# State space prologue: the second projection runs tile by tile between the tiles of the input projection

## The chip, the cores and the metric

The kernel runs on one core of a Trainium2 chip, as one program. The metric is the device time of one execution in microseconds (us). A core has five engines that run their own instruction queues and meet only at semaphores: TensorE (PE, with its weight loads shown apart as PEld), VectorE (DVE), ScalarE (ACT), GpSimd (POOL) and SyncE (SP), which here issues the DMA transfers of this stage. Matrix products go from SBUF into PSUM, which has eight banks, each 128 partitions by 512 fp32 numbers; in the code `ps[:, n, :]` is bank n.

## The reference

The program is a two-layer decoder over x of shape (4, 512, 512): a time mix, cross attention and a ternary feed-forward part in the first layer; a state space (Mamba) mixer, attention with a context and a mixture of experts in the second. Only the state space mixer is touched. For one of the four batches, with L = 512 tokens, 512 inputs, 1024 channels, 16 states and a rank of 128, it is:

```python
proj = jnp.einsum('blh,eh->bel', x, Win)
hs, gate = (proj[:, :DI], proj[:, DI:])
hs = jax.lax.conv_general_dilated(hs, Wconv, ..., padding=[(K - 1, 0)], feature_group_count=DI)
hs = _silu(hs + bconv[None, :, None])
ssm_p = jnp.einsum('bdl,pd->blp', hs, Wx)
dt_in, Bm, Cm = (ssm_p[..., :R], ssm_p[..., R:R + N], ssm_p[..., R + N:])
dt = jax.nn.softplus(jnp.einsum('blr,dr->bld', dt_in, Wdt) + bdt)
...   # scan over the tokens: h = exp(A dt) h + dt B hs; y = sum over the states of h C
y = (y + hs * D) * _silu(gate)
out = jnp.einsum('bdl,hd->blh', y, Wout)
```

## The kernel before

The mixer is the function `mamba`. Channels lie on partitions, in DC = 8 tiles of 128, and tokens on the free axis. The four batches (B = 4) follow one another in Python loops written out for each engine; the order on each engine is the order of the code, and there is no planner. One batch has three parts.

**The prologue.** On TensorE `in_projection` (lines 1334 to 1343) makes the eight tiles of hs: tile c takes four fp32 products (one for each of HC = 4 blocks of inputs) of 512 columns into bank 2 + c % 6, and then counts up `hs_psum`. The trace shows each fp32 product as two weight loads and two MATMUL rows. It waits for its piece of Win (`w_in_in`) and, from tile 6 on, for the convolution that frees its bank (`conv_done`). VectorE convolves each tile from PSUM into SBUF with one multiply (line 1463) and three multiply-adds (line 1466), and ScalarE applies SiLU (line 1293) and counts up `hs_ready`. When all eight tiles are ready, TensorE makes the second projection (lines 1363 to 1370, the products at line 1368): eight accumulating products with 32 weight columns (B and C together) into bank 2, and then eight with 128 weight columns (the input of dt) into bank 3. ScalarE copies each result out (line 1297), first the 32 rows of B and C into `bc`, then `dt_in`. From `bc`, SP writes 64 KB to DRAM (line 1190) and reads it back in eight transfers of 1 MB each (line 1194), which spread each row of B and C over all 128 partitions (`bcs`).

**The step size.** TensorE multiplies `dt_in` by Wdt in eight products (line 1374, banks 6 and 7), ScalarE moves them (line 1300) and runs Abs, Exp and Ln over 2 x 2048 columns each, and VectorE joins them (line 1475).

**The scan.** There are NU = 64 units (eight channel tiles, eight pairs of states). GpSimd makes dt B hs, ScalarE makes the decays into banks 2 to 5, VectorE scans, VectorE or GpSimd multiplies by C, and TensorE sums over the states with an identity (line 1400) into bank d % 2, that is, banks 0 and 1: the y banks. The same two banks also carry the gate half of the input projection (line 1350), the output projection of the batch before (line 1357), and the transposes ahead of the next batch's prologue (line 151). In the prologue nothing uses them.

Of the kernel before, what the change touches and what calls it, by code (L numbers as in the profile page):

```python
# [1074 lines left out]
DI, NS, RK, KC = 1024, 16, 128, 4  # L1075
DC = DI // P
# [19 lines left out]
def mamba(nc, ps, ident, eps, x_in, x_out, dram):  # L1096


    with ExitStack() as ctx:
# [6 lines left out]
        w_x = st.sb("w_x", [P, DC, RK + 2 * NS])  # L1106
# [5 lines left out]
        hs = st.sb("hs", [P, DC, T])  # L1112
# [6 lines left out]
        dt_in, bc = u[:, 0, :], u[0:2 * NS, 1, :]  # L1119
# [164 lines left out]
        @block.scalar  # L1284
        def _(act):
            act.wait_ge(col_in, 17)
            act.activation(neg_a[:, :, :], col[:, :, KC + 3:], ACT.Exp).then_inc(a_exp, 1)
            ln.scalar_sd(act, 0)
            ln.scalar_move(act, 0)
            for b in range(B):  # L1290
                for c in range(DC):
                    act.wait_ge(conv_done, 1 + DC * b + c + 1)
                    act.activation(hs[:, c, :], hs[:, c, :], ACT.Silu, bias=bconv[:, c:c + 1]).then_inc(hs_ready, 1)
                act.wait_ge(scanned, 1 + NU * b)
                for k, (src, dst) in enumerate(((ps[0:2 * NS, 2, :], bc), (ps[:, 3, :], dt_in))):
                    act.wait_ge(ssm_psum, 1 + 2 * b + k + 1)
                    act.activation(dst, src, ACT.Copy).then_inc(ssm_moved, 1)
                for d in range(DC):
                    act.wait_ge(dt_psum, 1 + DC * b + d + 1)
                    act.activation(dt[:, d, :], ps[:, 6 + d % 2, :], ACT.Identity, bias=bdt[:, d:d + 1]).then_inc(dt_z, 1)  # L1300
                for g in range(2):
                    act.wait_ge(dt_z, 1 + DC * b + 4 * (g + 1))
                    act.activation(soft[g], dt[:, 4 * g:4 * g + 4, :], ACT.Abs).then_inc(dt_abs, 1)
                for g in range(2):
                    act.wait_ge(dt_abs, 1 + 2 * b + g + 1)
                    act.activation(soft[g], soft[g], ACT.Exp, scale=-1.0).then_inc(dt_e, 1)
                for g in range(2):
                    act.wait_ge(dt_e, 1 + 2 * b + g + 1)
                    act.activation(soft[g], soft[g], ACT.Ln, bias=1.0).then_inc(dt_log, 1)
                act.wait_ge(da_cleared, 1 + b + 1)  # L1310
                act.wait_ge(a_ready, 2)
                for k in range(NU):
                    d, j = k // PU, k % PU
                    act.wait_ge(dt_ready, 1 + 2 * b + d // 4 + 1)
                    act.wait_ge(scanned, 1 + NU * b + max(k - 1, 0))
                    for i in range(2):
                        last = act.activation(da(k)[:, i, 1:], dt[:, d, 1:], ACT.Exp,  # L1317
                                              scale=neg_a[:, d, 2 * j + i:2 * j + i + 1])
                    last.then_inc(da_ready, 1)
                    if j == 5:  # L1320
                        act.wait_ge(gate_psum, 1 + DC * b + d + 1)
                        act.activation(gate(b, d), ps[:, (d + 1) % 2, :], ACT.Copy).then_inc(gate_moved, 1)
                    if d == 6 and j == 2 and b + 1 < B:
                        ln.scalar_sd(act, b + 1)
                for g in range(2):
                    act.wait_ge(gate_moved, 1 + DC * b + DC)
                    act.activation(gate(b, 4 * g, 4), gate(b, 4 * g, 4), ACT.Silu).then_inc(gate_ready, 1)
                if b + 1 < B:
                    ln.scalar_move(act, b + 1)

        @block.tensor
        def _(pe):

            def in_projection(b):
                pe.wait_ge(ln.xT_ready, 1 + HC * b + HC)
                for c in range(DC):
                    s, n = piece(b, c)
                    pe.wait_ge(w_in_in[s], n)
                    pe.wait_ge(conv_done, 1 + DC * b + max(c - 5, 0))
                    for h in range(HC):  # L1340
                        last = pe.matmul(ps[:, 2 + c % 6, :], w_in[:, s, h, :], xT[:, h, :],
                                         start=(h == 0), stop=(h == HC - 1))
                    last.then_inc(hs_psum, 1)

            def gate_products(b, d, hh):
                s, n = piece(b, DC + d)
                if hh[0] == 0:
                    pe.wait_ge(w_in_in[s], n)
                for h in hh:
                    last = pe.matmul(ps[:, (d + 1) % 2, :], w_in[:, s, h, :], xT[:, h, :],  # L1350
                                     start=(h == 0), stop=(h == HC - 1))
                if hh[-1] == HC - 1:
                    last.then_inc(gate_psum, 1)

            def out_products(b, i, bank, dd):
                for d in dd:
                    last = pe.matmul(ps[:, bank, :], gate(b, d)[:, 0, i * P:(i + 1) * P], w_out[:, d, :],
                                     start=(d == 0), stop=(d == DC - 1))
                if dd[-1] == DC - 1:
                    last.then_inc(o_ready, 1)  # L1360

            def batch(b):
                in_projection(b)
                pe.wait_ge(hs_ready, 1 + DC * b + DC)
                pe.wait_ge(w_x_in, 33)
                for k, (lo, hi) in enumerate(((RK, RK + 2 * NS), (0, RK))):
                    for c in range(DC):
                        last = pe.matmul(ps[0:hi - lo, 2 + k, :], w_x[:, c, lo:hi], hs[:, c, :],
                                         start=(c == 0), stop=(c == DC - 1))
                    last.then_inc(ssm_psum, 1)  # L1370
                pe.wait_ge(ssm_moved, 1 + 2 * b + 2)
                for d in range(DC):
                    pe.wait_ge(dt_z, 1 + DC * b + max(d - 1, 0))
                    pe.matmul(ps[:, 6 + d % 2, :], w_dt[:, d * P:(d + 1) * P], dt_in,
                              start=True, stop=True).then_inc(dt_psum, 1)
                pe.wait_ge(w_out_in, 17)
                for d in range(DC):
                    pe.wait_ge(gate_moved, 1 + DC * b + d)
                    if b and 1 <= d <= TT:
                        pe.wait_ge(added, 1 + TT * (b - 1) + d)  # L1380
                    for j in range(PU):
                        if j == 2:
                            pe.wait_ge(y_read, 1 + DC * b + d)
                            gate_products(b, d, (0, 1))
                        if j == 3:
                            gate_products(b, d, (2, 3))
                        if b and d < TT and j == 5:
                            pe.wait_ge(gate_moved, 1 + DC * b + d + 1)
                            pe.wait_ge(yg_p, 1 + b)
                            pe.wait_ge(yg_v, 1 + b)  # L1390
                            out_products(b - 1, d, (d + 1) % 2, range(0, 4))
                        if b and d < TT and j == 6:
                            out_products(b - 1, d, (d + 1) % 2, range(4, 8))
                        k = PU * d + j
                        if j in POOL_UNITS:
                            pe.wait_ge(weighted_p, 1 + NP * DC * b + weighted_before(k + 1, True))
                        else:
                            pe.wait_ge(weighted_v, 1 + NV * DC * b + weighted_before(k + 1, False))
                        for i in range(2):
                            last = pe.matmul(ps[:, d % 2, :], ident, slot(k)[:, i, :],  # L1400
                                             start=(j == 0 and i == 0), stop=(j == PU - 1 and i == 1))
                        last.then_inc(summed, 1)

            ln.tensor(pe, 0)
            for b in range(B):
                batch(b)
                if b + 1 < B:
                    pe.wait_ge(y_read, 1 + DC * b + DC)
                    ln.tensor(pe, b + 1)
            pe.wait_ge(yg_p, 1 + B)  # L1410
            pe.wait_ge(yg_v, 1 + B)
            for i in range(TT):
                out_products(B - 1, i, 4 + i, range(DC))
# [1326 lines left out]
```

## Time and profile before

| What | Value |
|---|---|
| Median of three runs | 5252.91 us (5252.09 to 5256.65) |
| The profiled execution | 5256.97 us |
| Its span, first to last instruction | 5255.2 us |
| Its mean granted TensorE clock | 0.92 of full speed |
| PE busy over the span | 4272.6 us (81%) |
| DVE, ACT, POOL busy | 2896.8, 1872.0, 1567.4 us |

The page divides the span into 40 slices; the state space mixer lies in the ninth to the eighteenth (about 1040 to 2300 us). In a timeline row, the first number is the start in us from the beginning of the span, the second the length of what is merged into the row, then come engine, line and operation, the tiles written and read, and `x` with the number of instructions; what stands in brackets is the idle time of that engine before the row and what ended it. A row of busy time by stretch gives the stretch, its length, then for each of PE, PEld, DVE, ACT and POOL its busy us and (x) its instructions, then the granted TensorE clock, the DMA engines' busy share and GB/s. A granted clock of 1.00 is TensorE's level of 2.4 GHz, 0.50 its level of 1.2 GHz, and a value between them is a mixture over the stretch.

### The profile page before, as it was taken

What the parts mean: (1) busy time and instruction counts of PE and PEld (TensorE: products, weight loads), DVE (VectorE), ACT (ScalarE), POOL (GpSimd) and SP (SyncE); (2) the same over time, 40 slices, a digit from 0 to 9 for tenths busy, and PEclk for the clock granted to TensorE, in tenths of its full rate; (3) what the DMA queues carried; (4) which work ended last, traced back from release to release, by engine and by line L of the source; (5) the groups of instructions that cost most, each with busy time, mean ns of one, the idle gap of its engine ahead of it and who ended that gap; (6) DMA issues with size and microseconds to landing.
All of it is one profiled execution on the core that took longest, in us unless ns stands there. A gap on an engine that the chain in (4) does not pass through costs nothing. (4 is left out here: it accounts for less than half of the span.)

```text
span 5255.2 us, 51242 instructions
## 1 busy us (share of the span) xinstructions
PE 4272.6 (81%) x13839; PEld 2169.4 (41%) x13854; DVE 2896.8 (55%) x4189; ACT 1872.0 (36%) x3146; POOL 1567.4 (30%) x1192
## 2 busy tenths in 40 slices
PE   7997434367687676869998998999994689999996
PEld 3443212122233222324554554554553455555553
DVE  7782388559588595856535545545544832222222
ACT  3432255434333434324534533543541012222221
POOL 0100000049396683940000000000000456555563
PEclk9998767689898898989999999999996799999998
DMA  2113401120200202011000000000003068888866
GB/s 97 49 55 130 154 8 40 65 98 10 94 22 22 91 12 89 14 72 71 1 33 25 1 33 25 1 33 16 1 1 145 1 152 197 201 200 199 195 133 161
DMA packets 202705, 386.97 MB, mean 74 GB/s; under 512 B 13856, under 2 KB 82080, under 8 KB 195744
## 3 DMA queue, kind: packets, MB, share of 16 engines
q1 hardware_dynamic: 159520, 284.13, 16.0%
q0 software_dynamic: 43008, 100.69, 9.9%
q8 instruction: 86, 1.41, 0.1%
q14 instruction: 91, 0.75, 0.0%
HBM read 287.25 MB, written 97.52 MB: 73 GB/s over the span
## 5 line engine op out<-in xcount | busy, mean ns | idle before, releaser
L1400 PE MATMUL ps<-mb_ring,ident 128*128 128x512 f32 x1024 | 521.9, 646 | 301.8 <-POOL mb_ring L1266 215.5
L2058 POOL TENSOR_SCALAR rt_at_row<-rt_count,rt_slot_row 128x128 f32<-128x128 f32 x128 | 83.1, 667 | 1848.8 <-DVE rt_entry L2326 1847.4
L1257 POOL TENSOR_TENSOR mb_ring<-mb_u,mb_bcs 128x2048 f32<-128x2048 f32 x128 | 578.2, 4525 | 47.9 <-PE ps L1400 46.8
L2581 PE MATMUL ps<-sp_w_gu,sp_xgT 128*128 x1536 | 529.9, 488 | 4.5 <-issue 1.6
L1317 ACT ACTIVATE ps<-mb_dt,mb_neg_a 128x511 f32<-128x511 f32 x512 | 329.3, 681 | 386.8 <-DVE ps L1431 309.3
L1400 PEld LDWEIGHTS ps<-mb_ring,ident 128*128 128x128 f32 x1024 | 195.9, 202 | 617.8 <-issue 346.9
L1654 ACT ACTIVATE ca_prob<-ps,ca_ntop,ca_q_scale 128x640 f32<-128x640 f32 (+3 forms) x256 | 267.4, 1045 | 417.9 <-DVE ca_ntop L1864 336.3
L1777 PE MATMUL ps<-ca_pT,ca_v 128*128 128x512 f32 (+3 forms) x1024 | 410.9, 525 | 0.6 <-ACT ca_pT L1665 0.5
L1431 DVE TENSOR_TENSOR_SCAN ps<-ps,mb_ring 128x1024 f32<-128x1024 f32 x160 | 367.1, 2294 | 48.5 <-ACT ps L1317 37.2
L2599 PE MATMUL ps<-sp_w_d,sp_hidT 96*128 x768 | 361.2, 593 | 0.0
L2510 POOL DMA_INDIRECT out_rows<-sp_y,sp_out_idx x192 | 308.1, 1605 | 175.6 <-POOL sp_out_idx L2504 160.4
L2631 DVE TENSOR_TENSOR sp_hid<-ps,sp_act_g 128x192 f32<-128x192 f32 x192 | 68.6, 357 | 503.8 <-ACT sp_act_g L2541 503.8
L2581 PEld LDWEIGHTS ps<-sp_w_gu,sp_xgT 128*128 128x128 f32 x1536 | 277.9, 191 | 159.8 <-issue 7.9
L1860 DVE TENSOR_REDUCE ca_top<-ps 128x1 f32<-128x640 f32 (+3 forms) x256 | 261.2, 1020 | 79.4 <-PE ps L1757 79.3
L2623 DVE TENSOR_SCALAR sp_y<-ps,ex_slot_share 128x512 f32<-128x512 f32 x192 | 144.1, 751 | 258.6 <-PE ps L2599 224.6
L2532 ACT ACTIVATE sp_xgT<-ps 128x512 f32<-128x512 f32 x192 | 114.6, 597 | 473.0 <-PE ps L2570 472.8
L1752 PE MATMUL ps<-ca_kT,ca_qT 128*128 128x512 f32 x512 | 263.5, 596 | 3.9 <-ACT ca_kT L1646 3.9
L1735 PE MATMUL ps<-ca_wq,ca_xT 128*128 128x512 f32 x512 | 234.9, 604 | 14.0 <-issue 11.7
L1767 PE MATMUL ps<-ident,ca_prob 128*128 128x128 f32 x1664 | 224.9, 273 | 23.9 <-DVE ca_prob L1873 23.9
L1767 PEld LDWEIGHTS ps<-ident,ca_prob 128*128 128x128 f32 x1664 | 194.4, 141 | 114.4 <-issue 84.0
L2499 POOL DMA_INDIRECT sp_xg<-xn_rows,sp_idx x192 | 193.6, 1009 | 155.1 <-POOL sp_idx L2495 146.9
L1665 ACT ACTIVATE ca_pT<-ps 128x512 f32<-128x512 f32 (+3 forms) x512 | 233.8, 511 | 3.7 <-PE ps L1767 3.7
(400 smaller groups left out, 7327.8 us busy)
## 6 DMA issues: line engine op xcount, KB each, us to landing
sp_w_gu<-in_guT SPq DMA_DIRECT2D x64, 768.0 KB, 6.7
mb_bcs<-bc_rows SPq DMA_DIRECT2D x32, 1024.0 KB, 11.5
sp_w_d<-in_downT SPq DMA_DIRECT2D x64, 384.0 KB, 8.6
mb_w_in<-in_WinT SPq DMA_DIRECT2D x64, 256.0 KB, 2.7
ctx_kv<-tm_kv SPq DMA_DIRECT2D x32, 256.0 KB, 2.1
sp_parts<-out_rows SPq DMA_DIRECT2D x8, 1024.0 KB, 7.4
tm_x_rows<-in_x SPq DMA_DIRECT2D x4, 1024.0 KB, 5.4
tm_ctxT<-in_ctxT SPq DMA_DIRECT2D x4, 1024.0 KB, 5.9
```

The costliest lines, as they stand in the source:

```text
L1257: pool.tensor_tensor(ring[:, s:s + 2, :, :].rearrange("p s n t -> p (s n) t"), u[:, d % 2, :].rearrange("p (a t) -> p a t", a=1).to_broadc ...
L1317: last = act.activation(da(k)[:, i, 1:], dt[:, d, 1:], ACT.Exp, scale=neg_a[:, d, 2 * j + i:2 * j + i + 1])
L1400: last = pe.matmul(ps[:, d % 2, :], ident, slot(k)[:, i, :], start=(j == 0 and i == 0), stop=(j == PU - 1 and i == 1))
L1431: dve.tensor_tensor_scan(h, da(k).rearrange("p n t -> p (n t)"), db, 0.0, ALU.mult, ALU.add).then_inc(scanned, 1)
L1654: act.activation(prob[:, k % 2, 0:w], ps[:, 2 * (k % 2):2 * (k % 2) + 2, :].rearrange("p a n -> p (a n)")[:, 0:w], ACT.Exp, bias=ntop[:, k ...
L1752: pe.matmul(ps[:, 2 * (k % 2), :], q, kT[:, h // HG, 0:MEM], start=True, stop=True)
L1767: last = pe.transpose(ps[:, 4 + half, a * P:(a + 1) * P], prob[:, k % 2, m * P:(m + 1) * P], ident)
L1777: last = pe.matmul(ps[:, 6 + h % 2, s0:T], v[:, m, h // HG * DH:(h // HG + 1) * DH], pT[h % 2][:, m, s0:T], start=(m == 0), stop=(m == KT ...
L1860: own.inc(dve.tensor_reduce(top[:, k % 2:k % 2 + 1], ps[:, 2 * (k % 2):2 * (k % 2) + 2, :].rearrange("p a n -> p (a n)")[:, 0:w], AX.X, AL ...
L2510: pool.indirect_dma_start(out_rows[s % ACCS], bass.IndirectOffsetOnAxis(ap=out_idx[s][:, 0:1], axis=0), y[s][:, :], None, compute_op=ALU.a ...
L2581: last = pe.matmul(ps[:, 2 + s % 2, 0:2 * FI], xgT[:, s % 2, c, :], w_gu[:, w * HC + c, :], start=(c == 0), stop=(c == HC - 1))
L2599: last = pe.matmul(ps[:, 6 + s % 2, :], hidT[:, s % 2, a, :], w_d[:, w * 2 + a, :], start=(a == 0), stop=(a == 1))
```

## The change

TensorE's second projection no longer stands behind the eight tiles. A new function `x_products(b, c)` makes both products of channel tile c (32 columns, then 128), and `in_projection` calls it for tile c - 2 behind each tile c from 2 on, and for tiles 6 and 7 at the end. Each call waits for SiLU of its own tile instead of one wait for all eight; the wait for Wx and Wdt moves ahead of the first call. The two sums now grow over the whole prologue, in banks 0 and 1 instead of 2 and 3, and ScalarE's two copies read from there. Nothing else is changed.

```diff
-                for k, (src, dst) in enumerate(((ps[0:2 * NS, 2, :], bc), (ps[:, 3, :], dt_in))):
+                for k, (src, dst) in enumerate(((ps[0:2 * NS, 0, :], bc), (ps[:, 1, :], dt_in))):
...
                     last.then_inc(hs_psum, 1)
+                    if c >= 2:
+                        x_products(b, c - 2)
+                for c in (DC - 2, DC - 1):
+                    x_products(b, c)
+
+            def x_products(b, c):
+                if c == 0:
+                    pe.wait_ge(w_x_in, 33)
+                pe.wait_ge(hs_ready, 1 + DC * b + c + 1)
+                for k, (lo, hi) in enumerate(((RK, RK + 2 * NS), (0, RK))):
+                    last = pe.matmul(ps[0:hi - lo, k, :], w_x[:, c, lo:hi], hs[:, c, :],
+                                     start=(c == 0), stop=(c == DC - 1))
+                    if c == DC - 1:
+                        last.then_inc(ssm_psum, 1)
...
             def batch(b):
                 in_projection(b)
-                pe.wait_ge(hs_ready, 1 + DC * b + DC)
-                pe.wait_ge(w_x_in, 33)
-                for k, (lo, hi) in enumerate(((RK, RK + 2 * NS), (0, RK))):
-                    for c in range(DC):
-                        last = pe.matmul(ps[0:hi - lo, 2 + k, :], w_x[:, c, lo:hi], hs[:, c, :],
-                                         start=(c == 0), stop=(c == DC - 1))
-                    last.then_inc(ssm_psum, 1)
                 pe.wait_ge(ssm_moved, 1 + 2 * b + 2)
```

## Rows read from the trace of the kernel before

**Rows 1.** Busy time by stretch: whole mixer, then prologue and scan of batch 0.

```profile
1039.00:2300.00 1261.00, 924.43 (x1985) 368.27 (x1986) 951.46 (x661) 494.98 (x693) 853.75 (x260) 0.91 0.14 51
1050.40:1099.60 49.20, 44.58 (x96) 17.16 (x96) 23.96 (x32) 8.20 (x11) 0.00 (x0) 0.93 0.29 99
```

**Rows 2.** Timeline: TensorE's projections and ScalarE's copies, batch 0.

```profile
1050.40 27.73 PE L1341 MATMUL ps<-mb_xT,mb_w_in 128*128 128x512 f32 x64 [0.69 <-ACT mb_xT L142]
1082.08 16.85 PE L1368 MATMUL ps<-mb_hs,mb_w_x 128*32 128x512 f32 x32 [3.95 <-ACT mb_hs L1293]
1091.97 0.59 ACT L1297 ACTIVATE mb_u<-ps 32x512 f32<-32x512 f32 x1 [9.94 <-PE ps L1368]
1098.97 0.60 ACT L1297 ACTIVATE mb_u<-ps 128x512 f32<-128x512 f32 x1 [6.41 <-PE ps L1368]
```

**Rows 3.** Timeline: input projection and copy of dt_in, batches 1, 2 and 3.

```profile
1357.09 27.73 PE L1341 MATMUL ps<-mb_xT,mb_w_in 128*128 128x512 f32 x64 [0.69 <-ACT mb_xT L142]
...
1405.91 0.60 ACT L1297 ACTIVATE mb_u<-ps 128x512 f32<-128x512 f32 x1 [6.42 <-PE ps L1368]
...
1676.94 27.73 PE L1341 MATMUL ps<-mb_xT,mb_w_in 128*128 128x512 f32 x64 [0.69 <-ACT mb_xT L142]
...
1724.47 0.60 ACT L1297 ACTIVATE mb_u<-ps 128x512 f32<-128x512 f32 x1 [6.42 <-PE ps L1368]
...
1992.81 27.73 PE L1341 MATMUL ps<-mb_xT,mb_w_in 128*128 128x512 f32 x64 [0.69 <-ACT mb_xT L142]
...
2041.22 0.60 ACT L1297 ACTIVATE mb_u<-ps 128x512 f32<-128x512 f32 x1 [6.42 <-PE ps L1368]
```

**Rows 4.** Timeline: convolution and SiLU of the last tile, batch 0.

```profile
1078.17 0.75 DVE L1463 TENSOR_SCALAR mb_hs<-ps,mb_col 128x512 f32<-128x512 f32 x1 [0.33 <-PE ps L1341]
1078.96 2.32 DVE L1466 SCALAR_TENSOR_TENSOR mb_hs<-ps,mb_col,mb_hs 128x511 f32<-128x511 f32 x3
1081.31 0.72 ACT L1293 ACTIVATE mb_hs<-mb_hs,mb_col 128x512 f32<-128x512 f32 x1 [2.71 <-DVE mb_hs L1466]
```

**Rows 5.** Waits in the mixer: total us, times, longest us.

```profile
PE ps L1368 <- ACT mb_hs L1293: 15.8, 4, 4.0
```

**Rows 6.** Busy time and granted clock by stretch inside batch 0's prologue.

```profile
1050.40:1077.90 27.50, 27.50 (x64) 12.07 (x64) 20.96 (x28) 5.60 (x8) 0.00 (x0) 1.00 0.32 100
...
1082.10:1087.60 5.50, 5.50 (x7) 1.23 (x8) 0.00 (x0) 0.00 (x0) 0.00 (x0) 0.50 0.00 0
1087.60:1091.70 4.10, 4.10 (x10) 0.88 (x8) 0.00 (x0) 0.00 (x0) 0.00 (x0) 1.00 0.00 0
```

**Rows 7.** Timeline of weight loads where 32 columns turn to 128, batch 0.

```profile
1090.85 0.11 PEld L1368 LDWEIGHTS ps<-mb_hs,mb_w_x 128*32 128x32 f32 x1 [0.32 <-issue]
1091.80 0.30 PEld L1368 LDWEIGHTS ps<-mb_hs,mb_w_x 128*128 128x128 f32 x2 [0.84 <-issue]
1092.33 0.19 PEld L1368 LDWEIGHTS ps<-mb_hs,mb_w_x 128*128 128x128 f32 x1 [0.24 <-issue]
```

**Rows 8.** Weight loads in cross attention: 128 rows, 1 row, 128 rows.

```profile
441.88 0.19 PEld L588 LDWEIGHTS ps<-ma_memory,ma_probT 128*128 128x128 f32 x1 [0.24 <-issue]
442.83 0.29 PEld L568 LDWEIGHTS ps<-ma_neg,ma_one_row 1*128 1x128 f32 x2 [0.76 <-issue]
443.88 0.30 PEld L570 LDWEIGHTS ps<-ma_memoryT,ma_xT 128*128 128x128 f32 x2 [0.76 <-issue]
444.42 0.19 PEld L570 LDWEIGHTS ps<-ma_memoryT,ma_xT 128*128 128x128 f32 x1 [0.24 <-issue]
```

**Rows 9.** Timeline: issue of the eight spreads, and their first users, batch 0.

```profile
1094.23 4.67 SPq L1194 DMA_DIRECT2D mb_bcs<-bc_rows  x8
...
1124.55 1.27 POOL L1248 TENSOR_TENSOR mb_u<-mb_dt,mb_hs 128x512 f32<-128x512 f32 x1 [125.69 <-DVE mb_dt L1475]
...
1130.58 2.29 DVE L1431 TENSOR_TENSOR_SCAN mb_ring<-ps,mb_ring 128x1024 f32<-128x1024 f32 x1 [6.17 <-POOL mb_ring L1257]
```

**Rows 10.** The spread tile in batch 0: time from issue to landing.

```profile
DMA to landing us min/median/max: 4.2/11.2/17.5
```

## The prediction

> **What bounds the kernel now.** I read the busy time by stretch first. Over the whole mixer no engine is full: VectorE is busy 951 of 1261 us, TensorE 924, GpSimd 854 [rows 1]. A share over stages with different limits says nothing about an edit in one of them, so I read the stretch that is edited. In batch 0 it runs from the first product of the input projection at 1050.40 to the start of the copy of `dt_in` at 1098.97, 48.57 us. In it GpSimd does nothing, ScalarE is busy 8 us, VectorE 24, TensorE 44.6 [rows 1, 2]. Nothing of the batch before is left to do meanwhile, and the step size, the scan and so the next batch all start from that copy. The prologue is therefore on the path of the end, four times, and whatever it loses or wins passes through one for one, unless a transfer that also starts here comes late.
>
> The timeline shows its pieces [rows 2]. TensorE makes the eight tiles in one stretch of 27.73 us, stands for 3.95 us, and makes the second projection in 16.85 us. The waits say the same for all four batches: 15.8 us in 4 times, for SiLU [rows 5]. What lies in that gap is the last tile's way through the other engines: from the end of the last product's turn (1082.08 less the gap, and less about 0.17 by which a product's record outlasts its turn, so 1077.96) to the next product at 1082.08 are 4.12 us, of which the convolution takes 0.75 + 2.32 and SiLU 0.72 [rows 4].
>
> The second projection is also slower than it need be. At a granted clock of 1.00 a product row has a turn of 0.429 us: a narrow weight load of 0.11 us stands 0.32 behind the one before it, so 0.43 from start to start [rows 7], and 64 rows take 27.73 us (64 turns are 27.46; the first adds 0.10 for a weight load that nothing hides, and the last outlasts its turn by 0.17) [rows 2]. After the gap the clock stands at 0.50, and only 7 rows fit in 5.5 us [rows 6]. From 1082.08 to the copy of B and C at 1091.97, less 0.20 (the 0.17 and 0.04 to the copy), the first 16 rows take 9.69 us; 16 turns are 6.86, the uncovered first load 0.10: about 2.7 us go to the low clock.
>
> **The change part by part.** *Products.* The count stays at 64 + 32 rows: 96 x 0.429 = 41.18 us, and 0.10 for the first load. What changes is their order.
>
> *Removed: the gap and the slow start.* The second projection of tiles 0 to 5 lies between tiles of the first, where TensorE has work. Only the last tile can still wait. TensorE ends input tile 7 after 64 turns and five pairs (tiles 0 to 4); then come the pairs of tiles 5 and 6, and tile 7 is ready 4.12 us behind the end of its input product. VectorE needs 3.4 us for a tile and gets one every 5.5 us or so, hence it starts on tile 7 at once.
>
> *Added: changes between 32 and 128 weight columns.* Before, a batch had two, and the first lay in the gap. Now each of the eight pairs has one into 32 columns and one back, 16 in all. Trace: where 32 columns turn to 128, the next load comes 0.95 us behind the last instead of 0.43; from the load at 1090.85 to the one at 1092.33 are three steps (the row with x2 holds two loads), 1.48 us instead of 1.29, so 0.19 us are lost [rows 7]. The way back, from 128 to 32, is nowhere in the trace at work without a gap. The nearest rows change the number of weight rows instead, to 1 and back: from 441.88 to 444.42 are five steps, 2.54 us instead of 2.15, for two changes: 0.195 each, in and out alike [rows 8]. I take 0.195 for both ways. Below I go to 0, if the narrow load (0.11 instead of 0.19) and the alternation of banks hid it all; above to 0.35, if a change waited for the whole record of a product (0.59) and then for a whole load (0.19) before the next could start, less the turn of 0.43. Below zero has no reason: no product becomes shorter. The sum is 16 x 0.195 = 3.12 us.
>
> Here the Trainium skill speaks against the change: its page "TensorEngine Tiling (Array Packing)", section Key Properties, says that changing the tiling mode, and not just the tile, drains the engine. The trace agrees, with the 0.19 us above; read as a full drain, the rule is the rival with 0.35 below.
>
> *Added: seven more waits for `hs_ready`, one wait moved.* All but the last find their count long reached: tile 0 is ready some 7.7 us into the prologue and first used at 10.4. Input tiles already have two such waits each, and 64 rows lie at one cadence through them [rows 2], so I cost them at 0. Queued behind each is the rest of TensorE's prologue and nothing else. Wx and Wdt were issued before the prologue; their wait is passed at 1060.8 instead of 1082, and if they were late, tile 3 would show it.
>
> *Last wait.* Input tile 7 ends at 0.10 + 27.46 + 5 x (4 x 0.429 + 0.39) = 38.09 us. The pairs of 5 and 6 end at 42.30. Tile 7 is ready at 38.09 + 4.12 = 42.21. The wait is just gone, with 0.09 us to spare.
>
> *Sum.* 0.10 + 41.18 + 3.12 = 44.40 us of turns; the copy of `dt_in` starts 0.20 behind, at 44.60. Against 48.57 this saves 3.97 in batch 0, which is 4.12 (gap) + 2.7 (clock) less 15 x 0.195 = 2.9 more changes. The other batches stood at 48.82, 47.53 and 48.41 us [rows 3]; together 193.33. After: 4 x 44.60 = 178.40. The saving is **14.9 us**.
>
> *Moved: B and C come later.* Their last product now stands second to last and no longer halfway: the copy starts about 1.0 us before that of `dt_in`, at 43.6 us instead of 41.57, 2.0 later. With it the store and the eight spreads of SP, and on SP's queue all that is behind them. The spreads are issued by 1098.9 and land at most 17.5 us later, so by 1116.4 [rows 9, 10], and by 1118.4 after. VectorE waits for all of them ahead of its first scan, at 1130.58, which will be at 1126.6; GpSimd needs the first pair, at 1124.55 less 4.0. So 8 us of cover remain, and the price is 0. The pieces of Win are freed later as well, as each tile now takes 5.5 us instead of 3.4, but nobody needs the gate pieces before the scan.
>
> *Banks.* Banks 0 and 1 have been read out before a prologue starts, since TensorE waits for the last transposes to be moved, and y needs them only in the scan. VectorE reads other banks meanwhile. Price 0.
>
> *The rest.* Step size and scan keep their instructions. But the scan has scatter of its own: from the copy of `dt_in` to the next input projection are 271.03 us in batch 1 and 268.34 in batch 2 [rows 3], with the same work. A shift in time can win or lose some of these 2.7 us per batch. I take 0 and widen the range by 5 us on either side.
>
> The profiled execution took 5256.97 us, with 5255.2 of span; its forecast is 5242.1. The median of the runs lies 4.1 lower: 5252.91 - 14.9 = **5238.0**. A measurement of this kernel can tell about 0.2%, 10.5 us, from no change.
>
> **The rivals.**
>
> *Changes cost nothing.* For it: the narrow loads are short. Against it: the 0.19 us in this very stage. Input tile 7 would end at 36.14, be ready at 40.26, so that TensorE waits 0.7 us there, and the copy would start at 42.18: 24.6 us saved, 5228.3. Chance 0.10.
>
> *Changes drain in full.* 16 x 0.35 = 5.6, the copy at 47.08, 188.3 for four, 5.0 saved: 5247.9, within 0.2%. For it: that the way from 128 to 32 was never seen. Against it: rows 8, where both ways cost alike. Chance 0.12.
>
> *The gain is not passed on.* The spreads or the scan take it back; for this the landings would have to come 8 us later than before. Then 5252.9, chance 0.07.
>
> *Slower: the clock falls in the mixed stretch.* A third of the rows now come with gaps at the changes, and half of these use 32 columns. If TensorE were granted 0.50 from tile 2 on, 80 rows would take 0.43 more each: 34.4 us per batch, the copy at 79, in all 122.7 us more than now, 5375.6. It decides from nine rows per batch at the low level (9 x 0.43 = 3.9, the saving of one batch). For it: the low level stands in each of the four prologues. Against it: it came there after a gap of 4 us, and the engine rose back to 1.00 while nothing but 32-column products ran, at 1087.6 [rows 6]; a loss of 0.2 us is a small part of each 2.1. Chance 0.07.
>
> **How the numbers follow.** The forecast has the remaining 0.64. Its own range is 5233 to 5243, from the scatter of the scan; a small part of it, some 0.05, lies within 0.2% (above 5242.4). Faster: 0.59 + 0.10 + 0.05 of the full drain (with a price between 0.2 and 0.35) = 0.74. Same: 0.05 + 0.07 + 0.06 = 0.18. Slower: 0.07 and a little of the third rival, 0.08. The range goes from the first rival's time to the second's, 5228 to 5249.
>
> **What would show it.** The rows of the second projection should start about 10.4 us behind the first product and end at 44.6, with a clock of 1.00 throughout; a wait of line 1368's successor for SiLU of at most 0.3 us; weight loads 0.95 us apart at every change; the copy of B and C at 43.6 and of `dt_in` at 44.6; the first scan some 4 us earlier after batch 0's start and still released by GpSimd. I am wrong if a clock of 0.50 stands in the prologue, if the way from 128 to 32 costs other than 0.2, or if the scan is longer by more than 3 us per batch.

## The result and the profile after

The changed kernel took 5238.98 us in the median of six runs (5232.57 to 5244.35), the kernel before 5253.59 us in six runs (5250.68 to 5257.45). The ratio is 0.9971, with a 95% interval of 0.9958 to 0.9984. So it is faster, by 14.6 us between the medians. The two profiled executions took 5256.97 and 5240.82 us.

A timeline of the changed kernel, batch 0. It answers to [rows 2]; first the begin of TensorE's stretch, then its end and the two copies, then the first scan, which answers to [rows 9].

```profile
1050.18 10.57 PE L1341 MATMUL ps<-mb_xT,mb_w_in 128*128 128x512 f32 x24 [0.69 <-ACT mb_xT L142]
...
1088.00 6.17 PE L1354 MATMUL ps<-mb_hs,mb_w_x 128*32 128x512 f32 x12
...
1093.21 0.59 ACT L1297 ACTIVATE mb_u<-ps 32x512 f32<-32x512 f32 x1 [1.24 <-PE ps L1354]
1094.20 0.60 ACT L1297 ACTIVATE mb_u<-ps 128x512 f32<-128x512 f32 x1 [0.40 <-PE ps L1354]
...
1125.81 2.29 DVE L1438 TENSOR_TENSOR_SCAN mb_ring<-ps,mb_ring 128x1024 f32<-128x1024 f32 x1 [6.17 <-POOL mb_ring L1257]
```

The first product starts at 1050.18, and no bracket with idle time stands before any later row of TensorE's two projections. The 12 rows at 1088.00 are the pairs of tiles 5, 6 and 7 in one piece. The copy of `dt_in` starts 44.02 us behind the first product, against 48.57 before. The scan follows 31.61 us behind the copy, in both kernels.

Busy time and granted clock of the changed kernel over the four prologues, from the first product to the copy of `dt_in`; the columns are those of [rows 6].

```profile
1050.20:1094.20 44.00, 43.97 (x96) 15.53 (x96) 23.97 (x32) 7.59 (x10) 0.00 (x0) 1.00 0.21 66
1353.70:1397.70 44.00, 43.97 (x96) 15.53 (x96) 23.98 (x32) 6.36 (x9) 0.00 (x0) 1.00 0.16 48
1667.20:1711.20 44.00, 43.96 (x96) 15.55 (x96) 23.97 (x32) 6.36 (x9) 0.00 (x0) 1.00 0.16 48
1980.70:2024.70 44.00, 43.98 (x96) 15.56 (x96) 23.98 (x32) 6.36 (x9) 0.00 (x0) 1.00 0.16 48
```

TensorE is busy 43.97 of 44 us, with a clock of 1.00 in all four; the low level of [rows 6] is gone. Before, the prologues had differed by up to 1.3 us; now they are alike. What differed was how long the low level lay on the second projection: 5.5, 6.0, 3.4 and 5.2 us in the four batches. At half the clock that is an estimated loss of some 10 us in all.

Where the time came from, worked out from the marks of the two traces (first product of each batch, copy of `dt_in`, end of the last scan):

| Part | Before | After | Difference |
|---|---|---|---|
| First products to copies of dt_in, four batches | 193.33 us | 176.10 us | -17.2 us |
| Copies of dt_in to the next batch's first product, or the end of the last scan | 1049.3 us | 1049.7 us | +0.4 us |
| Ahead of the mixer's first product | 1050.40 us | 1050.18 us | -0.2 us |
| Behind the last scan | 2962.1 us | 2962.7 us | +0.6 us |

The prologues give 17.2 us and nearly all of it reaches the end: the span fell by 16.5 us.

Last, what a change of weight columns costs, in the weight loads around the pair of tile 4 in the changed kernel, behind input tile 6. They answer to [rows 7]; `x2` again means two loads in one row.

```profile
1081.59 0.19 PEld L1341 LDWEIGHTS ps<-mb_xT,mb_w_in 128*128 128x128 f32 x1 [0.24 <-issue]
1082.53 0.14 PEld L1354 LDWEIGHTS ps<-mb_hs,mb_w_x 128*32 128x32 f32 x2 [0.76 <-issue]
...
1083.51 0.30 PEld L1354 LDWEIGHTS ps<-mb_hs,mb_w_x 128*128 128x128 f32 x2 [0.84 <-issue]
...
1084.05 0.19 PEld L1341 LDWEIGHTS ps<-mb_xT,mb_w_in 128*128 128x128 f32 x1 [0.24 <-issue]
```

From 1081.59 to 1084.05 are five steps, 2.46 us instead of 2.15: 0.31 us for both changes. The products' starts in the trace split it. At each change the next product starts 0.523 us after the last instead of 0.429, so 0.094 us are lost. The weight load of that product's successor then could not be hidden either; it adds 0.024 us if the columns are 32, and 0.105 us if they are 128. Into 32 columns a change costs 0.118 us, back to 128 it costs 0.198.

### The profile page after: what moved, and what is told of

Its sections match the earlier page's. It is cut to its first block and busy times, and to the rows that moved or that the text cites. A ratio compares the mean times of both kernels' runs of the same rounds, so it can differ in the third digit from the quotient of the medians.

```text
span 5238.7 us, 51256 instructions
## 1 busy us (share of the span) xinstructions
PE 4279.5 (82%) x13853; PEld 2166.4 (41%) x13854; DVE 2899.0 (55%) x4189; ACT 1873.4 (36%) x3146; POOL 1567.1 (30%) x1192
```

## The experiments

All marks in this section count from the first product of the batch's input projection, as above. They hardly vary: the four batches of one kernel differ by 0.01 us wherever the clock stays at 1.00. Times of whole executions vary far more, by some 10 us, so that a single one says little. The ratios of this section are to fifteen runs of the kernel before that were made beside these kernels, with a median of 5259.02 us, 5.4 us above that of the first six.

**Changes of columns taken away.** B and C now take 128 weight columns; the 96 extra sums are dt's and not read.

```diff
-                pe.wait_ge(w_x_in, 33)
-                for k, (lo, hi) in enumerate(((RK, RK + 2 * NS), (0, RK))):
+                pe.wait_ge(w_x_in, 49)
+                for k, (lo, hi) in enumerate(((0, RK), (2 * NS, 2 * NS + RK))):
...
+            wx_rows = dram["WxT"].rearrange("(c p) e -> p c e", p=P)
-            sp.dma_start(w_x[:, :, :], dram["WxT"].rearrange(...)).then_inc(w_x_in, 16)
+            sp.dma_start(w_x[:, :, 0:2 * NS], wx_rows[:, :, RK:RK + 2 * NS]).then_inc(w_x_in, 16)
+            sp.dma_start(w_x[:, :, 2 * NS:], wx_rows[:, :, 0:RK]).then_inc(w_x_in, 16)
```

> The changed kernel, but the product for B and C takes 128 weight columns instead of 32 (its own 32 and 96 of dt's, whose sums are not read), so that all products of the prologue have 128 columns. The tile of Wx is loaded by two transfers, B and C first. The count of product rows stays at 96 per batch. Theory A (a change of weight columns costs 0.118 us into 32 and 0.198 us back, by the trace of the changed kernel, 2.53 us per batch): the five pairs ahead of the end of input tile 7 take 1.72 us each, TensorE then waits some 0.65 us for tile 7, and dt_in is copied at 42.2 us instead of 44.03, 1.85 us less per batch, 7.4 us in all. Theory B (the extra 0.1 us around the second projection come from the alternation of banks, or from the waits ahead of it, not from the columns): dt_in is still copied at 44.0 us and weight loads still stand 0.95 us apart; no gain. Theory C (what costs is the exposed load alone, and a wide load costs more than the narrow one): 44.6 us or later.

Measured: `dt_in` is copied at 42.29 us in all four batches. 5236.16 us in the median of four runs, ratio to the kernel before 0.9956 (0.9941 to 0.9972). That interval overlaps the changed kernel's, so whole times do not tell the two apart; the marks do. The timeline of TensorE at the end of its stretch, batch 0 (L1356 is the second projection):

```profile
1084.31 3.60 PE L1356 MATMUL ps<-mb_hs,mb_w_x 128*128 128x512 f32 x8
1088.42 1.98 PE L1356 MATMUL ps<-mb_hs,mb_w_x 128*128 128x512 f32 x4 [0.52 <-ACT mb_hs L1295]
```

Eight rows from 1084.31 to the end of the last one's turn at 1087.74 (the record's end less 0.17) are 3.43 us, with nothing lost, though banks alternate and the waits are there. It is the columns that cost. And TensorE now does wait for tile 7: 0.52 us in the bracket, 0.68 from the end of the turn; about 0.65 was expected. Theory A holds, at 42.29 against 42.2.

**Half as many changes.** Two tiles at a time.

```diff
-                    if c >= 2:
-                        x_products(b, c - 2)
-                for c in (DC - 2, DC - 1):
-                    x_products(b, c)
+                    if c >= 3 and c % 2:
+                        x_products(b, c - 3)
+                x_products(b, DC - 2)
...
+                    for e in (c, c + 1):
+                        if k == 0:
+                            pe.wait_ge(hs_ready, 1 + DC * b + e + 1)
```

> The changed kernel with the second projection taken two tiles at a time: behind input tiles 3, 5 and 7 stand the products of tiles 0 and 1, 2 and 3, 4 and 5, and at the end those of 6 and 7, in each group both with 32 columns first and then both with 128. The rows are the same 96 per batch, the changes of weight columns are 8 instead of 16. Theory A (the price hangs on the change itself, 0.158 us in the mean of both ways): 8 x 0.158 = 1.27 us less, dt_in copied at 42.8 us instead of 44.03. Theory B (the price hangs on each 32-column product, or each tile, whatever stands beside it): 44.0 us.

Measured: `dt_in` at 42.76 us in all four batches, 1.27 us sooner than in the changed kernel, which is 0.159 us for each of the eight changes saved. The price hangs on the change. One profiled execution, 5237.73 us.

**The banks alone.** The kernel before, its order kept.

```diff
-                for k, (src, dst) in enumerate(((ps[0:2 * NS, 2, :], bc), (ps[:, 3, :], dt_in))):
+                for k, (src, dst) in enumerate(((ps[0:2 * NS, 0, :], bc), (ps[:, 1, :], dt_in))):
...
-                        last = pe.matmul(ps[0:hi - lo, 2 + k, :], w_x[:, c, lo:hi], hs[:, c, :],
+                        last = pe.matmul(ps[0:hi - lo, k, :], w_x[:, c, lo:hi], hs[:, c, :],
```

> The kernel before, with its second projection behind all eight tiles as it was, but into banks 0 and 1 instead of 2 and 3: the change of banks alone. Theory A (banks have no price): dt_in is copied 48.4 to 48.8 us behind the first product in batches 0, 1 and 3, and 47.5 to 48.8 in batch 2, the first scan 31.6 us behind that, time within 0.1% of before. Theory B (leaving banks 2 and 3 helps the decays or the cleared columns that use them next): the first scan comes sooner than 31.6 us behind the copy.

Measured: `dt_in` at 48.55, 48.76, 47.54 and 48.37 us (before 48.57, 48.82, 47.53 and 48.40), the first scan 31.6 us behind. One execution of 5257.31 us. The banks have no price here.

**The gap filled.** The kernel before, with work nobody reads in the place of the gap.

```diff
                 in_projection(b)
+                for _ in range(4):
+                    pe.matmul(ps[:, 0, :], ident, xT[:, 0, :], start=True, stop=True)
                 pe.wait_ge(hs_ready, 1 + DC * b + DC)
```

> The kernel before, with four more fp32 products (identity by the first block of xT, eight rows of 0.43 us, into bank 0, not read by anyone) between the last input tile and the wait for SiLU, so that TensorE works through most of the 4.1 us gap. Theory A (the gap itself makes the clock fall, and the fall costs 1.7 to 3.0 us per batch): the granted clock stays at 1.00, the second projection still starts at 31.7 us, its first 16 rows take 6.9 us instead of up to 9.7, dt_in is copied at 45.9 us in each batch, 9.9 us in all are saved and the time is 0.19% below before. Theory B (the clock falls for another reason, such as the columns in use or the length of the stretch): a clock of 0.50 stands in the prologue again and dt_in is copied at 47.5 us or later.

Measured: 5248.51 us in the median of ten runs against 5259.02, ratio 0.9983 (0.9973 to 0.9992). The timeline of TensorE and ScalarE's copy of `dt_in`, batch 0:

```profile
1050.53 27.73 PE L1341 MATMUL ps<-mb_xT,mb_w_in 128*128 128x512 f32 x64 [0.69 <-ACT mb_xT L142]
1078.10 3.60 PE L1365 MATMUL ps<-mb_xT,ident 128*128 128x512 f32 x8
1082.21 14.12 PE L1370 MATMUL ps<-mb_hs,mb_w_x 128*32 128x512 f32 x32 [0.52 <-ACT mb_hs L1293]
...
1096.37 0.60 ACT L1297 ACTIVATE mb_u<-ps 128x512 f32<-128x512 f32 x1 [6.41 <-PE ps L1370]
```

Busy time and clock over the filler, and over the first 16 rows of the second projection:

```profile
1078.10:1081.60 3.50, 3.50 (x9) 1.33 (x7) 3.00 (x4) 0.79 (x2) 0.00 (x0) 1.00 0.26 75
1082.20:1089.10 6.90, 6.89 (x16) 1.68 (x16) 0.00 (x0) 0.00 (x0) 0.00 (x0) 1.00 0.00 0
```

The second projection starts 31.68 us behind the first product, as before, so nothing is hidden yet. But its 32 rows take 14.12 us instead of 16.85 [rows 2], at a clock of 1.00. `dt_in` is copied at 45.84 us in each batch, so the clock alone was worth 193.33 - 183.36 = 10.0 us in four batches. What made it fall was the gap: the 32 columns and the order of the products are the same.

**One tile late.**

```diff
-                    if c >= 2:
-                        x_products(b, c - 2)
-                for c in (DC - 2, DC - 1):
-                    x_products(b, c)
+                    if c >= 1:
+                        x_products(b, c - 1)
+                x_products(b, DC - 1)
```

> The changed kernel with the second projection one tile late instead of two; the changes of columns stay at 16. Theory A (a tile is ready 4.12 us behind the end of its input product, and the two tiles of delay are what hides this): TensorE waits 0.7 us behind input tile 1, nowhere from tile 2 to 6, since tile and pair take 5.5 us together, and 2.1 us ahead of the pair of tile 7; dt_in is copied at 46.8 us, and the clock stays at 1.00, no gap being long. Theory B (the wait at the end is hidden by something other than the pairs of tiles 5 and 6): 44.0 us.

Measured: `dt_in` at 46.66 us. TensorE waits at the two places named and nowhere else:

```profile
1055.69 2.07 PE L1353 MATMUL ps<-mb_hs,mb_w_x 128*32 128x512 f32 x4 [0.61 <-ACT mb_hs L1293]
...
1092.47 2.10 PE L1353 MATMUL ps<-mb_hs,mb_w_x 128*32 128x512 f32 x4 [1.92 <-ACT mb_hs L1293]
```

The pairs of tiles 5 and 6 are what hides tile 7's way through VectorE and ScalarE. The one profiled execution took 5242.13 us, only 1.3 us more than that of the changed kernel, where 2.64 us per batch would give 10.6: in this trace the stages behind the mixer were 10 us shorter than in the changed kernel, 2952.7 instead of 2962.7 us, with no change made there. This is why the marks are compared and not single times. The clock stayed at 1.00 over all four prologues, in spite of the two short waits.

**Three tiles late, no changes of columns.** The kernel of 128 weight columns with `c >= 3`, `x_products(b, c - 3)` and a tail of tiles 5, 6 and 7.

> The kernel wide (128 weight columns for B and C) three tiles late instead of two, B and C still first. Theory A (what kept wide at 42.29 us was a wait of 0.8 us for tile 7, which a third pair of 1.72 us covers): no wait ahead of any product of the second projection, dt_in copied at 41.5 us, the first scan 31.6 us behind that at 73.1 us. Then of the 1.58 us by which the first scan of wide_lag3_dt is ahead of that of wide, 0.8 come from the third tile and 0.8 from the order of the two products. Theory B (all of it came from the order): 42.3 us.

Measured: `dt_in` at 41.50 us, the first scan at 73.1 us, and 16 rows of the second projection in one piece at the end. The third tile is worth 0.79 us per batch once the changes no longer fill the time. One execution, 5230.19 us.

**And the product of dt first.**

```diff
-                for k, (src, dst) in enumerate(((ps[0:2 * NS, 0, :], bc), (ps[:, 1, :], dt_in))):
+                for k, (src, dst) in enumerate(((ps[:, 0, :], dt_in), (ps[0:2 * NS, 1, :], bc))):
...
-                sp.wait_ge(ssm_moved, 1 + 2 * b + 1)
+                sp.wait_ge(ssm_moved, 1 + 2 * b + 2)
...
-                pe.wait_ge(ssm_moved, 1 + 2 * b + 2)
+                pe.wait_ge(ssm_moved, 1 + 2 * b + 1)
...
-                for k, (lo, hi) in enumerate(((0, RK), (2 * NS, 2 * NS + RK))):
+                for k, (lo, hi) in enumerate(((2 * NS, 2 * NS + RK), (0, RK))):
```

> The kernel wide, and two more edits: the second projection stands three tiles late instead of two, and of each pair the product for dt goes first and that for B and C second, with the waits turned round to match (TensorE waits for the copy of dt_in alone, SP for both copies). Theory A (the chain of TensorE's rows sets the prologue, and the two copies are worth taking out of it): no wait for tile 7 is left, since three pairs take 5.2 us; all rows end at 41.3 us, dt_in is copied at 40.6 us beside the last product for B and C, and the products with Wdt start at 41.3 us instead of 44.7 us in the changed kernel: 3.4 us per batch, 13.5 us in all, 0.26% below the changed kernel and 0.55% below the kernel before. Theory B (the spreads of B and C or ScalarE become the bound): the copy of B and C at 41.5 us holds back ScalarE's first copy of the step size or the first scan comes later than 31 us behind the products with Wdt, and half of this or more is lost.

Measured: 5223.62 us in the median of five runs, ratio to the kernel before 0.9938 (0.9924 to 0.9951). It beats both kernels; its whole interval lies below the changed kernel's. Timeline, batch 0 (first product at 1049.08):

```profile
1083.52 7.03 PE L1356 MATMUL ps<-mb_hs,mb_w_x 128*128 128x512 f32 x16
1090.44 7.70 PE L1383 MATMUL ps<-mb_u,mb_w_dt 128*128 128x512 f32 x16
...
1089.79 0.60 ACT L1299 ACTIVATE mb_u<-ps 128x512 f32<-128x512 f32 x1 [2.21 <-PE ps L1356]
1090.59 0.59 ACT L1299 ACTIVATE mb_u<-ps 32x512 f32<-32x512 f32 x1 [0.20 <-PE ps L1356]
1091.61 0.69 ACT L1302 ACTIVATE mb_dt<-ps,mb_col 128x512 f32<-128x512 f32 x1 [0.43 <-PE ps L1383]
```

The products with Wdt start at 41.36 us with no idle time before them, instead of 44.67 in the changed kernel. The copy of B and C stands between two copies of ScalarE and delays neither. The first scan comes at 72.31 us against 75.63, so the whole 3.3 us per batch arrive there. Of the 1.58 us by which it is ahead of the kernel with 128 columns and two tiles' delay (73.89 us), 0.78 come from the third tile and 0.80 from the order of the two products.

## Why the prediction was right, and where it was off

*What bounds.* The copy of `dt_in` sets the rest of the batch: in all nine kernels (eight changed in this way or that, and the one before) the first scan stood 31.6 us behind it, also where the product of dt came first. What the prologue wins is passed on to the first scan; what the scan then does with it is told below.

*Gap and clock.* Both terms held, each by a run of its own. The gap is the last tile's way through VectorE and ScalarE, and two pairs of products hide it: with one there is a wait of 1.92 us. The low clock came from the gap: filled with useless work it stayed away, and the marks gave back 10.0 us. In the change's own sum the clock gave 10.0 us, the gap 4 x 4.12 = 16.5 us, and the 15 more changes took 4 x 2.33 = 9.3 us. That makes 17.2 us, which is what the marks show. (The forecast's own three terms for batch 0 add up to 3.9 and not 3.97 us, by rounding.)

*The price of a change of columns was mis-sized.* I took 0.195 us for both ways, from one change to 128 and from changes of rows. To 128 it is 0.198. Into 32 it is 0.118, as a load of 32 columns left uncovered adds only 0.024 us. A way into 32 that costs other than 0.2 us was one of the signs I had named of being wrong, and in this term I was. Hence 2.53 us per batch instead of 3.12, and `dt_in` at 44.02 to 44.03 us instead of 44.60. In four batches this is 2.3 us that I left out of the saving: 17.2 instead of 14.9. The rival at no cost (42.18 us) is what the run without changes of columns shows, 42.29 us; the full drain (47.08 us) is ruled out. The Trainium skill's page "TensorEngine Tiling (Array Packing)", section Key Properties, says that a change of tiling mode drains the engine. The trace agrees that a change costs time, 0.094 us plus the uncovered load, and not the 0.35 us that I had taken for a full drain.

*The last wait.* I had the pairs of tiles 5 and 6 end 0.09 us after tile 7 was ready. With the smaller price they end 0.06 us before it by the same sum; the trace shows no wait, as the first product of tile 7 starts 0.523 us behind the one before it, like every first product behind a change. So the cover is just used up, and therefore the changes of columns cost less than they seem: of the 2.53 us that they take, their removal brings 1.74, and the rest turns into a wait until a third pair covers it.

*B and C later.* The copy starts at 43.03 us, 1.5 later than before and not 2.0. GpSimd and not a landing still released the first scan. The banks cost nothing, by their own run.

*The scan.* I took 0 with a scatter of 2.7 us per batch. The part behind the copy of `dt_in` changed by +1.4, -1.5, +1.1 and -0.6 us in the four batches. That this adds up to only 0.4 us is luck: in the run without changes of columns and in the one with the gap filled this part was 3.1 us longer in sum than before, with the same instructions. The traces tie it to the clock. Batch 1 took 271.03 us before and 269.53 after, and most of the difference arose in 45 us near the end of its scan, where the granted clock was 0.81 before and 0.92 after (the columns are those of [rows 6], the first row is of the kernel before):

```profile
1618.90:1663.90 45.00, 30.79 (x57) 11.75 (x55) 39.97 (x25) 14.18 (x23) 34.89 (x12) 0.81 0.04 11
1610.70:1655.70 45.00, 28.30 (x59) 11.02 (x58) 42.33 (x25) 16.59 (x26) 35.45 (x12) 0.92 0.04 12
```

Over the nine kernels it is alike. Beside one low stretch of 30.7 us near the start of the part, which all of them have, batch 1 took 269.3 to 269.5 us in the three with 13.7 us more at the low level, 269.5 to 269.9 in the three with 20.5, and 270.7 to 271.0 in the three with 23.9 or 30.7. Batches 0 and 2 go the same way in the main, batch 3 does not. No run changed the clock there by itself, and a longer scan may as well bring the low level as the other way round. So the cause stays open.

*The time.* 5238.98 us against 5238.0. That this is closer than the marks (17.2 against 14.9) is partly chance, as the runs of the changed kernel spread over 12 us and the scan's differences happened to cancel.

## What to carry to other kernels

An accumulation that waits for a chain of other engines should be laid between the products that feed the chain, late by as many tiles as it takes for their interleaved products to outlast the chain. Here the chain takes 4.12 us: two pairs of 2.03 us cover it to within 0.06 us, and of the faster pairs of 1.72 us it takes three. Count what the engine's clock loses in the gap as well, for it was worth over half as much as the gap itself. And if the interleaved products have another width of weights, give them the same width where PSUM rows are free: the wider product took the same 0.429 us a row here, and each alternation cost 0.12 to 0.20 us.

## What I had not expected of the hardware

A product with 32 weight columns and one with 128 take the same turn of 0.429 us for 512 fp32 columns, but a change into 32 costs 0.118 us and one back 0.198 us, while changes of weight rows between 1 and 128 looked alike both ways (0.195 us each, taken together) [rows 8]. Stages that no edit touched (all behind the mixer) took 2952.7 to 2965.0 us in different traces, a scatter nearly as large as the gain.
